# Sharing the sign and mask work of a 15-step threshold search between ScalarE and VectorE

### What is the reference?

```python
logits = x_flat @ Wr                                # 22,528 tokens x 8 experts
probs = jax.nn.softmax(logits, axis=0)
vals, idx = jax.lax.top_k(probs.T, C)               # C = 1024
selected = x_flat[idx]
h = jax.nn.gelu(jnp.einsum('ecd,edf->ecf', selected, W1) + b1[:, None, :], approximate=False)
out_e = jnp.einsum('ecf,efd->ecd', h, W2) + b2[:, None, :]
weighted = vals[..., None] * out_e
output = jnp.zeros_like(x_flat).at[idx.reshape(-1)].add(weighted.reshape(-1, Dd))
```

### What was edited?

The third candidate's signs are now all ScalarE's, in two activations of 6 and 5 blocks, each with its own count of the semaphore `b_cs`; VectorE's mask for the last 3 blocks of that candidate goes. TensorE's matmuls are put in a new order: the first candidate's 11 blocks, 6 blocks of signs, 6 and 5 blocks of the second candidate, and the last 5 blocks of signs. In the first step the second piece of signs waits for the late part of `hi`.

```diff
--- before.py
+++ after.py
@@ -49,8 +49,8 @@
 EARLY_N = PARTS[0] + PARTS[1]
 HI_BITS = 14
 LO_BITS = 16
-BY_ACT = 8 * 128
 FIRST_PART = 6
+ACT_PART = 6
 EARLY_BLOCKS = EARLY_N // 128
 HI_STEPS = HI_BITS // 2
 STEPS = (HI_BITS + LO_BITS) // 2
@@ -763,15 +763,16 @@
                 pe.wait_ge(b_mk, masked)
                 for n in blocks:
                     last = pe.matmul(B[4][:, k * E:(k + 1) * E], reach[:, k, n * 128:(n + 1) * 128], members_b[:],
-                                     start=False, stop=(k == 1 and n == BLOCKS - 1))
+                                     start=False, stop=False)
                 return last
 
-            def count_signs(i):
-
-                pe.wait_ge(b_cs, i)
-                for n in range(BY_ACT // 128):
-                    pe.matmul(B[4][:, 2 * E:3 * E], reach[:, 2, n * 128:(n + 1) * 128], nmembers_b[:],
-                              start=False, stop=False)
+            def count_signs(done, blocks):
+
+                pe.wait_ge(b_cs, done)
+                for n in blocks:
+                    last = pe.matmul(B[4][:, 2 * E:3 * E], reach[:, 2, n * 128:(n + 1) * 128], nmembers_b[:],
+                                     start=False, stop=(n == BLOCKS - 1))
+                return last
 
             def sum_of_columns(i):
                 pe.wait_ge(b_cf, i)
@@ -779,20 +780,20 @@
 
             def threshold_step(i):
                 pe.matmul(B[4][:, 0:3 * E], ones_b[:], halves_b[:], start=True, stop=False)
-                count_columns(2, 4 * i - 2, range(BY_ACT // 128, BLOCKS))
-                count_columns(0, 4 * i - 1, range(BLOCKS))
-                count_columns(1, 4 * i, range(FIRST_PART))
-                count_signs(i)
-                count_columns(1, 4 * i + 1, range(FIRST_PART, BLOCKS)).then_inc(b_fo, 1)
+                count_columns(0, 3 * i - 1, range(BLOCKS))
+                count_signs(2 * i - 1, range(ACT_PART))
+                count_columns(1, 3 * i, range(FIRST_PART))
+                count_columns(1, 3 * i + 1, range(FIRST_PART, BLOCKS))
+                count_signs(2 * i, range(ACT_PART, BLOCKS)).then_inc(b_fo, 1)
                 sum_of_columns(i)
 
             pe.matmul(B[4][:, 0:3 * E], ones_b[:], halves_b[:], start=True, stop=False)
             count_columns(0, 1, range(EARLY_BLOCKS))
             count_columns(1, 2, range(EARLY_BLOCKS))
-            count_signs(1)
-            count_columns(2, 3, range(BY_ACT // 128, BLOCKS))
-            count_columns(0, 4, range(EARLY_BLOCKS, BLOCKS))
-            count_columns(1, 5, range(EARLY_BLOCKS, BLOCKS)).then_inc(b_fo, 1)
+            count_signs(1, range(ACT_PART))
+            count_columns(0, 3, range(EARLY_BLOCKS, BLOCKS))
+            count_columns(1, 4, range(EARLY_BLOCKS, BLOCKS))
+            count_signs(2, range(ACT_PART, BLOCKS)).then_inc(b_fo, 1)
             sum_of_columns(1)
             with pe.Fori(2, HI_STEPS + 1) as i:
                 threshold_step(i)
@@ -1149,10 +1150,13 @@
             steps(act, step)
 
 
-            def count(numbers):
-
-                act.activation(reach[:, 2, 0:BY_ACT], numbers[:, 0:BY_ACT], ACT.Sign, bias=cand[:, 2:3], scale=-1.0
-                               ).then_inc(b_cs, 1)
+            SIGNS = (slice(0, ACT_PART * 128), slice(ACT_PART * 128, GN))
+
+            def count(numbers, parts=SIGNS):
+
+                for part in parts:
+                    act.activation(reach[:, 2, part], numbers[:, part], ACT.Sign, bias=cand[:, 2:3], scale=-1.0
+                                   ).then_inc(b_cs, 1)
 
             def exp_rows(e):
 
@@ -1171,8 +1175,10 @@
             exp_part(0)
             act.wait_ge(b_in, 1)
             act.wait_ge(b_hl, 1)
-            count(hi)
+            count(hi, SIGNS[0:1])
             exp_part(1)
+            act.wait_ge(b_hl, 2)
+            count(hi, SIGNS[1:2])
             with act.Fori(1, HI_STEPS) as i:
                 act.wait_ge(b_ca, i)
                 count(hi)
@@ -1184,7 +1190,7 @@
             act.wait_ge(b_lr, 16 * 16)
             act.wait_ge(b_in, 2)
             act.wait_ge(b_lw, 1)
-            act.wait_ge(b_cs, HI_STEPS)
+            act.wait_ge(b_cs, 2 * HI_STEPS)
             for e in range(STEPS - HI_STEPS):
                 if e:
                     act.wait_ge(b_ca, HI_STEPS - 1 + e)
@@ -1422,7 +1428,7 @@
                     dve.tensor_copy(own_s[:, k * E:(k + 1) * E], group_s[:, 0:128:GRP])
                 dve.tensor_scalar(nmembers_b[:], group_s[:, 0:128:GRP], -0.5, None, ALU.mult)
                 dve.memset(halves_b[:, 0:2 * E], 0.0)
-                dve.memset(halves_b[:, 2 * E:3 * E], BY_ACT * GRP / 2 / 128 / 128)
+                dve.memset(halves_b[:, 2 * E:3 * E], GN * GRP / 2 / 128 / 128)
                 dve.memset(wanted_s[:], float(CAP))
                 dve.memset(half_rows[:], GN / 2)
                 dve.tensor_copy(before_b[:], before_s[:])
@@ -1547,7 +1553,7 @@
                 last.then_inc(b_in, 1)
 
             half = FIRST_PART * 128
-            MASKS = ((2, slice(BY_ACT, GN)), (0, slice(0, GN)), (1, slice(0, half)), (1, slice(half, GN)))
+            MASKS = ((0, slice(0, GN)), (1, slice(0, half)), (1, slice(half, GN)))
 
             def count(numbers, masks):
 
@@ -1580,11 +1586,11 @@
                         dve.scalar_tensor_tensor(out=cand[:], in0=gain[:].to_broadcast([128, 3]), scalar=bit,
                                                  in1=base[:], op0=ALU.mult, op1=ALU.add).then_inc(b_ca, 1)
                         dve.wait_ge(b_ca, i - (first > 1))
-                        count(numbers, MASKS[0:2])
+                        count(numbers, MASKS[0:1])
                     dve.scalar_tensor_tensor(out=t, in0=gain[:], scalar=bit, in1=t, op0=ALU.mult,
                                              op1=ALU.add).then_inc(b_tu, 1)
                     if i < last:
-                        count(numbers, MASKS[2:4])
+                        count(numbers, MASKS[1:3])
                     dve.wait_ge(b_tu, i)
                     if i < last - 1:
                         at = 3 * (i - 1)
@@ -1605,7 +1611,7 @@
             dve.wait_ge(b_ps, 2)
             dve.tensor_copy(hi[:, EARLY_N:GN], halves[:, 1, EARLY_N:GN]).then_inc(b_hl, 1)
             dve.wait_ge(b_hl, 2)
-            count(hi, (MASKS[0], (0, LATE_PART)))
+            count(hi, ((0, LATE_PART),))
             dve.tensor_scalar(reach[:, 1, LATE_PART], hi[:, LATE_PART], cand[:, 1:2], None, ALU.is_ge
                               ).then_inc(b_mk, 1)
             search(hi[:], thr[:, 0:1], 1, HI_STEPS)
```

### What did one profiled run look like?

One profiled execution on the slowest core, in us unless ns is written; L12 is line 12 of the kernel. 1 busy time (PEld: TensorE's weight loads), 2 busy tenths in 40 slices (PEclk: granted clock), 3 DMA queues, 4 the chain that ended last, 5 costly groups with the idle time before them and its releaser, 6 DMA issues.

```text
span 997.1 us, 25437 instructions
## 1 busy us (share of the span) xinstructions
PE 902.6 (91%) x6929; PEld 853.5 (86%) x6929; DVE 648.4 (65%) x2362; ACT 714.4 (72%) x1699; POOL 646.5 (65%) x768
## 2 busy tenths in 40 slices
PE   7999999999999999999999999999745499999363
PEld 7999999999999999999999999999634377776162
DVE  5777777777777777777777777777767832321010
ACT  4888888888888888888888888887546145554021
POOL 3666776677677667767766776775200378888885
PEclk9999999999999999999999999999955579999676
DMA  7344344434434443443344444345430013333332
GB/s 236 103 122 125 109 110 128 116 109 120 124 109 109 125 120 109 120 124 109 108 124 123 109 120 124 109 113 186 140 56 3 22 53 43 41 43 40 37 38 26
DMA packets 108512, 99.36 MB, mean 100 GB/s; under 512 B 35263, under 2 KB 90047, under 8 KB 108223
## 3 DMA queue, kind: packets, MB, share of 16 engines
q1 hardware_dynamic: 95023, 90.32, 32.3%
q0 software_dynamic: 11264, 8.40, 6.4%
q10 hardware_dynamic: 2192, 0.24, 0.2%
HBM read 70.92 MB, written 27.98 MB: 99 GB/s over the span
## 4 chain that ended last, share of the span: by engine, by line
PE 73%; POOL 12%; DVE 6%; issue 5%; DMA 2%; ACT 1%; SPq 0%; DVEq 0%; ACTq 0%; POOLq 0%
PE bank L398 11%; PE bank L399 11%; PE bank L400 11%; POOL out L1874 9%; PE bank L637 9%; PE bank L582 4%; PE bank L680 4%; PE bank L647 4%; PE bank L672 3%; POOL xs L1864 3%; PE bank L676 3%; PE bank L593 2%; PE bank L650 2%; PE bank L658 1%; PE bank L765 1%
## 5 line engine op out<-in xcount | busy, mean ns | idle before, releaser
L1787 POOL TENSOR_TENSOR parts<-xs,parts 128x858 fp32r<-128x858 f32 x124 | 250.4, 2020 | 14.0 <-ACT parts L989 13.8
L1005 ACT ACTIVATE shared<-bank,bup_s 128x352 f32<-128x352 f32 x256 | 134.2, 550 | 33.1 <-PE bank L400 33.1
L1799 POOL TENSOR_TENSOR rs<-rs,half_s 128x3 f32<-128x3 f32 x128 | 118.6, 927 | 10.0
L398 PE MATMUL bank<-parts 128*128 128x286 f32 x384 | 121.2, 316 | 1.5 <-DVE parts L1290 1.5
L989 ACT CAST parts<-xs 128x858 fp32r<-128x858 f32 x128 | 115.8, 904 | 8.9 <-DMA xs<-in_x 5.0
L1792 POOL TENSOR_TENSOR parts<-shared,parts 128x352 fp32r<-128x352 f32 x64 | 60.9, 951 | 88.7 <-ACT parts L1010 88.7
L1864 POOL DMA_INDIRECT xs<-xm_dram,row x64 | 62.2, 972 | 81.3 <-DVE row L1703 62.4
L1874 POOL DMA_INDIRECT out<-lg_y,row x64 | 101.2, 1581 | 19.9 <-issue 19.2
L400 PE MATMUL bank<-parts 128*128 128x286 f32 x384 | 113.5, 296 | 0.0
L399 PE MATMUL bank<-parts 128*128 128x286 f32 x384 | 113.1, 294 | 0.0
L1030 ACT ACTIVATE xm<-h,shift,rs 128x128 f32<-128x128 f32 x192 | 94.4, 494 | 15.6 <-POOL shift L1806 15.6
(11 more groups left out here) (222 smaller groups left out, 2539.5 us busy)
## 6 DMA issues: line engine op xcount, KB each, us to landing
xs<-in_x SPq DMA_DIRECT2D x128, 429.0 KB, 3.3
w_s<-in_w SPq DMA_DIRECT2D x2, 2048.0 KB
out<-h SPq DMA_DIRECT2D x64, 56.0 KB
xm_dram<-xm SPq DMA_DIRECT2D x64, 56.0 KB
out<-h SPq DMA_DIRECT2D x64, 55.5 KB
xm_dram<-xm SPq DMA_DIRECT2D x64, 55.5 KB
shared<-in_txt SPq DMA_DIRECT2D x64, 32.0 KB, 2.9
out<-h SPq DMA_DIRECT2D x64, 32.0 KB
```

The costliest lines, as they stand in the source:

```text
L398: pe.matmul(to, w_lo, x_hi, start=start, stop=False)
L1005: act.activation(hid[:, m, 0:2 * TOK], of[:, 0:2 * TOK], ACT.Relu, bias=bup_s[:, m:m + 1]).then_inc(s_ra, 1)
L1787: pool.tensor_tensor(xs_lo[:, part, :], xs[:, par, part, :], xs_hi[:, part, :].bitcast(f32), ALU.subtract).then_inc(s_xl, 1)
L1799: pool.tensor_tensor(rs[:, 1, :], rs[:, 0, :], half_s[:, 0:3], ALU.pow).then_inc(s_r[1], 1)
```

### How fast was the old version?

| What | Before |
|---|---|
| Median of 3 runs | 998.48 us (997.98 to 999.16) |
| Profiled execution, its own time | 998.9 us |
| Its span in the trace | 997.1 us |
| Busy share of the span: PE, DVE, ACT, POOL | 91%, 65%, 72%, 65% |
| One step of the search, from candidate to candidate (755.28 to 758.29 us) | 3.01 us |
| The search, first mask to last counting matmul | 727.8 to 775.6 us |

### What did the forecast say?

The prediction took each search step to be bound by when TensorE can start its last five counting matmuls after the candidates. 0.8 us over 14 steps plus 0.2 us in the first gave about +1.0 us: 999.4 us, range 998.4 to 1000.7.

### What happened to the run time?

The kernel needs nearly the same time, 0.28% more.

The changed kernel takes 1001.87 us (median of 18 executions, 999.12 to 1004.91) against 999.21 us for the kernel before (18 executions beside it): a ratio of 1.0028, 95% interval 1.0021 to 1.0035, so 2.1 to 3.5 us slower. The execution whose trace is read here took 999.12 us, the shortest of the 18, with a span of 997.3 us.

The account below looks back on a forecast made before the run.

Parts of the forecast that it names:

- The direction and the path through the search: Search steps: slower by about 1.0 us, 0.1%, through ScalarE's signs to TensorE's last five matmuls; within 0.2% had chance 0.8.
- VectorE's saving is lost, because ScalarE becomes what ends the step: Each search step: VectorE ends about a quarter of a microsecond sooner, but last matmuls start at 1.725 us instead of 1.67.
- Pieces of 0.935 and 0.83 us, the second ending at 1.675 us: ScalarE's sign passes of 768 and 640 columns, at 0.836 ns a column and 0.29 us fixed, overlapping by 0.09 us.
- 0.055 us in each of 14 steps and 0.2 us in the first, +1.0 us: Search: later signs add 0.8 us over 14 steps; the first step's second piece, waiting for hi, adds 0.2 us.
- The stages after the search only shift: Everything behind the search: starts later but takes no longer, so nothing is added there.
- The range: Whole kernel: 998.4 to 1000.7 us around 999.4; chances 0.05 faster by over 0.2%, 0.8 within, 0.15 slower.

### Why was the prediction wrong?

The direction and the path through the search were right; the stages behind the search, which the prediction put at nothing, were not. Forecast were 999.4 us, at most 1000.7, and a difference most likely within 0.2%. Measured were 1001.87 us and +0.28%: 2.7 us more than before, and 2.0 us when both kernels were measured again. The main cause that the runs show is that ScalarE's sign passes now end each step of the search, so that the search takes 47.45 us instead of 46.25: 1.2 us of the loss. The rest most likely arises behind the search, and its cause is open.

- *VectorE's saving is lost, because ScalarE becomes what ends the step.* Right, and the main cause of the measured loss. VectorE's last mask is ready 1.29 us into a step instead of 1.51, but ScalarE's two passes end only at 1.66 us, and the last five matmuls start at 1.71 us instead of 1.67. A step takes 3.07 us instead of 3.01, and the whole search is 1.20 us longer (47.44, 47.38 and 47.37 us in further traces of the changed search, against 46.26 and 46.20 of the unchanged one). With the split and the new order kept but the three blocks given back to VectorE, the search took 45.93 us and the kernel 999.48 us, against 999.39 us of the kernel before. A copy put into each step of the kernel before, which only delays a step by the same 0.06 us, some 0.9 us in all, made it slower too, by 1.9 us (0.8 to 2.5).
- *Pieces of 0.935 and 0.83 us, the second ending at 1.675 us.* Right to 0.02 us: 0.935 and 0.812, ending at 1.66. Each cut of a pass costs 0.18 us: three pieces took 1.84 us. The Trainium skill ("VectorE: DVE Perf Modes", section "The TRN2 errata — SBUF-src ops pay a fixed extra latency per instruction") says that ScalarE pays 224 cycles per instruction beside one per element; at its 1.2 GHz that would be, as an estimate from that page, 0.187 us a piece and 0.833 ns a column. The traces agree for what a cut adds, 0.18 us, and for a column, 0.836 ns; the record of one pass taken alone holds more beside its columns, 0.29 us, of which 0.09 overlap with the next pass.
- *0.055 us in each of 14 steps and 0.2 us in the first, +1.0 us.* Nearly right: 0.06 us in 13 steps and 0.20 us in the first. The first step over `lo` was counted like any other and lost 0.18 us: no update of the threshold stands between its masks, so it had taken 1.98 us from the first mask to the counts where others took 2.05, which is of no use once ScalarE ends the step, and ScalarE begins 0.05 us behind VectorE there. The sum in the search is 1.2 us instead of 1.0.
- *The stages after the search only shift.* This is the step that failed: it put at nothing what follows the search, without a reason from the rows. With all that follows the search left out of both kernels they differ by 0.7 us, in five executions of each that overlap, and their searches by 1.1; whole, they differ by 2.7 and 2.0 us, with 1.3 us as the lowest that the second interval allows. So 0.8 to 1.5 us beyond the search's 1.2 most likely arise behind it, in code that the change doesn't touch. The traces show two places. From the end of the search until GpSimd had added back all but the last piece it took 206.48 to 206.93 us in four traces with a search no longer than before, and 206.88 to 207.22 us in five with a longer one, some 0.4 us more on average. Then GpSimd waits for the last piece, which TensorE computes: 0.75, 0.30 and 0.30 us where the search was no longer, and 0.31, 1.63, 1.34 and 0.70 us where it was. These waits follow TensorE's clock: the two longest came when TensorE's mean granted clock over the last piece was 0.51 and 0.53, those of 0.70 and 0.75 at 0.63 and 0.62, the rest at 0.65 to 0.77. With that adding back left out, the kernels differ by 1.5 us.
- *What stays open.* Why these stages take longer isn't settled. Half clock at the end isn't the changed kernel's own: the last 16 matmuls of the last piece took 3.78 us at a granted clock of 0.50 in one execution of the changed kernel and 2.05 us at 1.00 in another, and in the kernel before 3.75 us. One trace of the changed kernel shows no extra wait (0.31 us), and with the signs in three pieces the search was 2.8 us longer and the kernel only 2.2 us slower (1.6 to 3.8). So the excess doesn't grow with the delay, and whether the longer search makes half clock at the end more frequent, or the executions drew it more often, the runs don't tell. What is shown is 1.2 us in the search; the other 0.8 to 1.5 us most likely arise behind it, and are only partly explained.
- *The range.* Its upper end lay 2.2 us above the median of before that it started from, 998.48 us of three executions; 18 executions gave 999.21, so 0.7 us of it was spent on that. Of the 2.5 us between forecast and measurement, this is 0.7, the search's sum 0.2, and nearly all of the rest is what goes beyond the search. A sum right to 0.2 us doesn't carry a range that narrow when executions of one kernel spread over 4 us.

### What carries over to other kernels?

When two engines share the work of a closed loop, compare the times at which each one's last piece is ready, not their busy times: here VectorE was relieved by 0.22 us a step and ScalarE, which had held nothing up, became the later one. Price a split by its fixed part (0.18 us a pass on ScalarE here), and give the piece with the latest end the least to do behind it. A change of about 0.1%, 1 us here, is smaller than the 4 us over which executions of one kernel spread: a trace shows where it acts, and only many executions show what it is worth. A single trace can mislead as well: in one execution of the kernel with the copy, one step of the 15 took 0.35 us longer than its neighbours.

### What did the runs show of the hardware?

TensorE's granted clock at the end of the kernel differs between executions of one program: the same 16 matmuls of the changed kernel ran at 1.00 in one and at 0.50 in another, which is worth 1.7 us on them and 1.3 us on GpSimd's wait. The Trainium skill ("TensorE: Matmul & The Clock Gate", section "What's actually happening") says that what decides on the clock runs freely and isn't reset when a kernel starts, so that the same kernel changes over at other places from run to run. The traces agree that the place differs; the reason for it no run here shows.

What such a change of clock costs depends on what waits for the work. In the kernel before the 16 matmuls ran at half clock as well, and GpSimd waited 0.75 us instead of 1.63, since the stretch of the last piece ahead of them had a mean granted clock of 0.70 instead of 0.51, and the 16 began 0.9 us sooner in it. Ahead of the search executions spread too: the late part of `hi` was copied at 729.3 to 734.0 us in the traces of these kernels, whose programs agree ahead of the search; what spreads them isn't shown.

A small VectorE instruction that nobody waits for isn't free in a chain: the copy of 128 x 1 numbers took 0.15 us by its record and lengthened each step by 0.06 us (3.07 against 3.01). Moving such an instruction from one place of the chain to another cost nothing (46.20 against 46.25 us).
